# Output projection of a four-layer kernel: bias on GpSimd, four homes for the residual, and turns between the last tiles

## What was changed

The bias of a block is added by GpSimd in one instruction for the whole block, and no longer by the vector engine in four. The residual has a home for each block: two of the four lie at the end of the attention's `pt` tiles, and all are loaded without waiting for a store. The turns of block 0 stand between the tiles of the projection of block 3, and their low parts between the additions of its tiles. ScalarE makes the high parts of block 0 before it scales block 2. What lies on the new homes waits for the last stores (`sh_hi`), and chunk 1 of the shared expert waits for the last addition.

```diff
@@ class Kept(LayerNorm), new
+    def __init__(self, b, src, dst, pairs):
+        LayerNorm.__init__(self, b, src, dst, slots=2, act_scales=True, res=pairs[0])
+        self.pairs = pairs
+        self.loaded = [b.sem(f"ln_loaded{i}") for i in range(NB)]
+    def block(self, i):
+        return self.pairs[i // 2][:, (i % 2) * TT:(i % 2 + 1) * TT, :]
+    def tile(self, i, t):
+        return self.pairs[i // 2][:, (i % 2) * TT + t, :]
+    def load(self, eng, i):
+        eng.dma_start(self.block(i), self.src[:, i * TT:(i + 1) * TT, :]).then_inc(self.loaded[i], DMA)
+    def wait_loaded(self, eng, i):
+        eng.wait_ge(self.loaded[i], DMA)
@@ class Outcome
-        self.ln = LayerNorm(b, src, dst, slots=2, act_scales=True,
-                            res=b.overlay("ln_res", [P, 2 * TT, C], later + 2 * size))
+        self.ln = Kept(b, src, dst, [b.overlay(f"ln_res{n}", [P, 2 * TT, C], at) for n, at in enumerate((later + 2 * size, last_at))])
...
+    def add_bias(self, pool, i):
+        if i == 0:
+            pool.wait_ge(self.ow.bias_loaded, DMA)
+        self.ln.wait_loaded(pool, i)
+        rows = self.ln.block(i)
+        pool.tensor_tensor(rows, rows, self.ow.bias[:, :].rearrange("p (o c) -> p o c", o=1).to_broadcast([P, TT, C]), ALU.add)\
+            .then_inc(self.biased, 1)
+
+    def project(self, pe, i, after=None):
...
             mm.then_inc(self.done, 1)
+            if after:
+                after(t)
-    def add(self, dve, i):
-        for t in range(TT):
+    def add(self, dve, i, tiles=range(TT)):
+        for t in tiles:
             if t == 0:
-                dve.wait_ge(self.ow.bias_loaded, DMA)
-                dve.wait_ge(self.ln.loaded, (i + 1) * DMA)
-            tile = self.ln.tile(i, t)
-            dve.tensor_tensor(tile, tile, self.ow.bias[:, :], ALU.add).then_inc(self.biased, 1)
-        for t in range(TT):
-            dve.wait_ge(self.biased, i * TT + t + 1)
+                dve.wait_ge(self.biased, i + 1)
             dve.wait_ge(self.done, i * TT + t + 1)
             self.ln.add(dve, i, t, self.bank[t][:, :])
@@ attend
+        last_at = b.next_at() - 2 * TT * C * 4
@@ attend, sync
                     out.ln.load(sp, 0)
+                    out.ln.load(sp, 1)
...
             store(UNITS - 1, 1)
+            sp.wait_ge(pv_done, UNITS * NS)
+            out.ln.load(sp, 2)
+            out.ln.load(sp, 3)
             out.load(sp, 2, pv_done)
-            out.ln.load(sp, 1)
             out.load(sp, 3, pv_done)
@@ attend, tensor
-            for i in range(NB):
+            for i in range(NB - 1):
                 out.project(pe, i)
@@ attend, vector
             out.add(dve, 2)
-            out.add(dve, 3)
@@ experts, on_sync
         out.ln.store(sp, 0)
-        out.ln.load(sp, 2)
+        sp.wait_ge(out.ln.stored, DMA)
         stage(0)
...
         out.ln.store(sp, 1)
-        out.ln.load(sp, 3)
+        sp.wait_ge(out.ln.stored, 2 * DMA)
@@ experts, on_gpsimd
         out.ln.prepare(pool)
+        out.add_bias(pool, 0)
+        out.add_bias(pool, 1)
         out.ln.root(pool, 0)
+        out.add_bias(pool, 2)
         out.ln.root(pool, 1)
         pool.wait_ge(sw_hi, 1)
         pool.tensor_tensor(sg_lo[:, :, 0:INNER], raw_gu[:, 0], f32(sg_hi[:, :, 0:INNER]), ALU.subtract).then_inc(sw_lo, 1)
         pool.wait_ge(sw_hi, 2)
         pool.wait_ge(sw_lo, 1)
         pool.tensor_tensor(sg_lo[:, :, INNER:], raw_router[:, :, :], f32(sg_hi[:, :, INNER:]), ALU.subtract).then_inc(sw_lo, 1)
+        out.add_bias(pool, 3)
         pool.wait_ge(sw_hi, 3)
         pool.wait_ge(sw_lo, 2)
+        out.ln.root(pool, 2)
         pool.tensor_tensor(su_lo[:, :, :], raw_gu[:, 1], f32(su_hi[:, :, :]), ALU.subtract).then_inc(sw_lo, 1)
-        out.ln.root(pool, 2)
         out.ln.root(pool, 3)
@@ experts, on_scalar
+            if c == 0:
+                act.wait_ge(out.ln.stored, (NB - 1 + TT) * DMA)
             act.activation(sh_hi[0:rows, i % SHB, m, :], sh[0:rows, s, :], ACT.Copy).then_inc(sh_hi_ready, 1)
...
         act.activation(su_hi[:, :, :], raw_gu[:, 1], ACT.Copy).then_inc(sw_hi, 1)
+        x_high(0)
         out.scale(act, 2)
         act.wait_ge(raw_d_loaded, DMA)
         act.activation(sd_hi[:, :, :], raw_d[:, :, :], ACT.Copy).then_inc(sw_hi, 1)
-        x_high(0)
         out.scale(act, 3)
@@ experts, on_tensor
+            if c == 1:
+                pe.wait_ge(out.ln.added, NT)
...
-        pe.wait_ge(small_loaded, DMA)
-        for k in range(KT):
-            turn(0, k)
+        def turn_first(t):
+            if t == 0:
+                pe.wait_ge(small_loaded, DMA)
+            elif t < TT - 1:
+                turn(0, 2 * t - 2)
+                turn(0, 2 * t - 1)
+
         pe.wait_ge(freed, UNITS * 2 * 2)
-        pe.wait_ge(out.ln.added, NT)
+        out.project(pe, NB - 1, turn_first)
@@ experts, on_vector
-        x_low(0)
+        out.add(dve, NB - 1, (0, 1))
+        x_low(0, (0, 1))
+        out.add(dve, NB - 1, (2,))
+        x_low(0, (2, 3))
+        out.add(dve, NB - 1, (3,))
```

More of the change, by code:

```diff
@@ L147, in rows @@
         return bass.ds((i % self.slots) * TT + t if self.slots > 1 else t, count)
+    def block(self, i):
+        return self.res[:, self.rows(i, 0, TT), :]
     def tile(self, i, t):
@@ L157, in load @@
         eng.dma_start(self.res[:, self.rows(i, 0, TT), :], self.src[:, bass.ds(i * TT, TT), :]).then_inc(self.loaded, DMA)
+    def wait_loaded(self, eng, i):
+        eng.wait_ge(self.loaded, (i + 1) * DMA)
     def last(self, i):
@@ L169, in store @@
         alone(eng)
-        eng.dma_start(self.dst[:, bass.ds(i * TT, TT), :], self.res[:, self.rows(i, 0, TT), :]).then_inc(self.stored, DMA)
+        eng.dma_start(self.dst[:, bass.ds(i * TT, TT), :], self.block(i)).then_inc(self.stored, DMA)
     def finish(self, eng):
@@ L181, in add @@
         if t == 0:
-            dve.wait_ge(self.loaded, (i + 1) * DMA)
+            self.wait_loaded(dve, i)
         dve.tensor_tensor(tile, term, tile, ALU.add).then_inc(self.added, 1)
@@ L1531, in low, with block, wait_loaded, __init__ @@
             .then_inc(self.lo_ready, 1)
+class Kept(LayerNorm):
+    def __init__(self, b, src, dst, pairs):
+        LayerNorm.__init__(self, b, src, dst, slots=2, act_scales=True, res=pairs[0])
+        self.pairs = pairs
+        self.loaded = [b.sem(f"ln_loaded{i}") for i in range(NB)]
+    def block(self, i):
+        return self.pairs[i // 2][:, (i % 2) * TT:(i % 2 + 1) * TT, :]
[3 more added lines that the diff above has]
+        eng.dma_start(self.block(i), self.src[:, i * TT:(i + 1) * TT, :]).then_inc(self.loaded[i], DMA)
+    def wait_loaded(self, eng, i):
+        eng.wait_ge(self.loaded[i], DMA)
 class Outcome:
-    def __init__(self, b, src, dst, o_in, o_stored, ow, mx, last_bank, freed):
+    def __init__(self, b, src, dst, o_in, o_stored, ow, mx, last_bank, last_at, freed):
         size = KT * TB * 4
@@ L1581, in low @@
                 .then_inc(self.lo_ready, 1)
-    def project(self, pe, i):
+    def add_bias(self, pool, i):
[6 more added lines that the diff above has]
+    def project(self, pe, i, after=None):
         if i == 0:
@@ L1651, in attend @@
         PER_UNIT = len(narrow.pieces) // UNITS
-        out = Outcome(b, src, dst, o_out, o_stored, ow, mx, st[0], ((UNITS - 2) * NS, (UNITS - 1) * NS))
+        out = Outcome(b, src, dst, o_out, o_stored, ow, mx, st[0], last_at, ((UNITS - 2) * NS, (UNITS - 1) * NS))
         banks = [num, mx.bank[0]], [den, mx.bank[1]], [mx.bank[2], st[0]], [st[1], st[2]]
@@ L2529, in on_vector, with x_low @@
     def on_vector(dve):
-        def x_low(i):
-            for k in range(KT):
+        def x_low(i, ks=range(KT)):
+            for k in ks:
                 dve.wait_ge(x_hi_ready, i * KT + k + 1)
```

## What the kernel has to compute

```python
out = jnp.einsum('bhqk,bhkd->bqhd', attn, v).reshape(b, t, c)
return out @ out_w.T + out_b                      # attention's output projection
...
x = _layernorm(x + _L1_attn_ref(x, qkv_w, qkv_b, out_w, out_b))
# fourth layer, on flat = x
g = flat @ shared_gate.T
u = flat @ shared_up.T
shared_out = jax.nn.sigmoid(g) * u @ shared_down.T
logits = flat @ router_w.T                        # softmax, top 2 of 8 experts, routed experts in bf16
...
x = _layernorm(x + shared_out + routed)
```

## The kernel as it stood

| what | value |
|---|---|
| time, median of 3 runs | 1641.59 us (1639.93 to 1642.12) |
| time of the profiled execution | 1648.87 us |
| its span | 1647.1 us |
| TensorE busy | 1495.1 us (91%) |
| vector engine busy | 992.3 us (60%) |
| ScalarE busy | 613.8 us (37%) |
| GpSimd busy | 458.0 us (28%) |
| TensorE in the chain that ended last | 25% of the span |

### Its profile

The page is one execution under the profiler, slowest core; times in us unless marked ns, Lnnn a source line. Parts: engine busy times, 40 slices in busy tenths (PEclk is TensorE's granted clock), DMA queues, the critical chain, the costliest instruction groups (busy, mean ns, idle before and its releaser), DMA issues. The chain is left out here.

```text
span 1647.1 us, 22741 instructions
## 1 busy us (share of the span) xinstructions
PE 1495.1 (91%) x7682; PEld 1088.8 (66%) x7696; DVE 992.3 (60%) x1920; ACT 613.8 (37%) x1075; POOL 458.0 (28%) x385
## 2 busy tenths in 40 slices
PE   6999839999999999999589989999999897897996
PEld 4778628778888888888477774444444366675554
DVE  4877848765554554552232477777787376556664
ACT  4333234542431441341122114555555635331544
POOL 0333323321440440341223221221212214102770
PEclk9999959999999999999799998999999898999999
DMA  5111064631430420330444776666663546812336
GB/s 179 64 40 52 28 237 141 211 110 39 149 93 0 164 91 25 114 91 7 147 172 174 223 221 152 185 185 184 185 168 113 199 177 230 307 48 100 103 97 221
DMA packets 105180, 223.38 MB, mean 136 GB/s; under 512 B 9280, under 2 KB 35264, under 8 KB 104192
## 3 DMA queue, kind: packets, MB, share of 16 engines
q1 hardware_dynamic: 101344, 211.96, 39.7%
q0 software_dynamic: 3744, 10.23, 2.0%
HBM read 157.54 MB, written 64.36 MB: 135 GB/s over the span
## 5 line engine op out<-in xcount | busy, mean ns | idle before, releaser
L881 POOL TENSOR_TENSOR ff_w_lo<-ff_raw,ff_w_hi 128x1024 fp32r<-128x1024 f32 x64 | 153.6, 2400 | 233.5 <-ACT ff_w_hi L915 233.5
L1759 ACT ACTIVATE at_pt<-at_st 128x512 f32<-128x512 f32 (+3 forms) x384 | 164.3, 497 | 142.2 <-PE at_st L1791 141.2
L1097 DVE TENSOR_TENSOR ff_h_lo<-ff_hf,ff_h_hi 128x512 f32 (+1 forms) x64 | 148.5, 2321 | 54.8 <-ACT ff_h_hi L929 54.6
L1791 PE MATMUL at_st<-mx_qp,mx_kp 98*128 98x512 f32 (+3 forms) x288 | 104.7, 396 | 15.1 <-ACT at_pt L1759 10.6
L915 ACT ACTIVATE ff_w_hi<-ff_raw 128x1024 fp32r<-128x1024 f32 x64 | 68.0, 1062 | 123.6 <-PE ff_up L116 119.4
L1791 PEld LDWEIGHTS at_st<-mx_qp,mx_kp 98*128 98x128 f32 x288 | 54.9, 198 | 73.9 <-issue 35.1
L114 PE MATMUL ff_gate<-ff_x_hi,ff_w_lo 128*128 128x512 f32 x256 | 100.7, 393 | 1.5 <-ACT ff_x_hi L909 1.5
L115 PE MATMUL ff_gate<-ff_x_lo,ff_w_hi 128*128 128x512 f32 x256 | 100.6, 393 | 0.0
L116 PE MATMUL ff_gate<-ff_x_hi,ff_w_hi 128*128 128x512 f32 x256 | 100.5, 393 | 0.0
L114 PE MATMUL ff_dn<-ff_down_hi,ff_h_lo 128*128 128x512 f32 x256 | 100.2, 391 | 0.0
L114 PE MATMUL ff_up<-ff_x_hi,ff_w_lo 128*128 128x512 f32 x256 | 99.8, 390 | 0.0
(11 more groups left out here) (448 smaller groups left out, 3646.0 us busy)
## 6 DMA issues: line engine op xcount, KB each, us to landing
ff_raw<-in_Wug SPq DMA_DIRECT2D x64, 512.0 KB, 3.6
at_raw<-in_expert_gu SPq DMA_DIRECT2D x16, 704.0 KB, 11.9
mx_qp<-q_hi SPq DMA_DIRECT2D x12, 512.0 KB, 5.6
mx_kp<-k_hi SPq DMA_DIRECT2D x12, 512.0 KB, 10.8
at_raw<-in_expert_d SPq DMA_DIRECT2D x8, 768.0 KB, 14.3
expert_gu_bf<-at_cast SPq DMA_DIRECT2D x16, 352.0 KB, 11.3
ex_e_gu<-expert_gu_bf SPq DMA_DIRECT2D x8, 704.0 KB, 8.3
tm_raw_x<-in_xT SPq DMA_DIRECT2D x4, 1024.0 KB, 6.5
```

The costliest lines, as they stand in the source:

```text
L881: pool.tensor_tensor(w[j][1][:, :, :, :], raw[:, j], f32(w[j][0][:, :, :, :]), ALU.subtract)\
L1097: dve.tensor_tensor(h_lo[:, bass.ds(n + j, 1), :], hf[:, j:j + 1, :], f32(h_hi[:, bass.ds(n + j, 1), :]), ALU.subtract).then_inc(h_lo_read ...
L1759: act.activation(pt[:, s % PT, h, off:TB], st[(s * HG + h) % ST][:, off:TB], ACT.Exp, scale=SCALE).then_inc(exp_done, 1)
L1791: pe.matmul(st[(s * HG + h) % ST][:, off:TB], kp[j][0:ROWS, h, kt * P:(kt + 1) * P], qp[j][0:ROWS, h, qc * TB + off:(qc + 1) * TB], start= ...
```

## Timing with the edit

The kernel now needs 0.62% more time.

The changed kernel takes 1653.66 us (median of 10 runs, 1647.05 to 1657.44) against 1642.41 us of the kernel before in the same session (10 runs): ratio 1.0062, 95% interval 1.0043 to 1.0080. It is slower, by some 10 us. The prediction said slower, 1645.0 us, with a range of 1638 to 1650 us: the direction holds, the time lies outside.

The account below looks back on a forecast made before the run. TensorE was taken to bound the stretch, until GpSimd's last roots and the reload limit it. With 7.5 and 3 us gone and 3.7, 2, 6 and 2.7 added, given as about 3.4 us slower, it predicted 1645.0 us, range 1638 to 1650.

Parts of the forecast that it names:

- the end is set by the reload behind GpSimd's last roots, not by TensorE: Behind the last projection tile, TensorE arrives near 1392 us and waits some 6 us for turned rows landing near 1397.5 to 1400.
- GpSimd adds a block's bias in about 4.5 us: Bias of a whole block on GpSimd, 2048 columns: about 4.5 us, priced from 3.23 us for 1408 and 3.48 for 1536.
- The roots of block 2: On GpSimd behind the fourth bias: 2.4 us, needed by the vector engine's statistics of block 3.
- the fourth bias comes at about 1369.5 us: GpSimd's bias for the last block stands behind the router's and gate's low parts, so at about 1369.5 us.
- the first low part at 1375: Vector engine's first low part at 1375 us, not 1382, leaving TensorE idle some 3.7 us before the third turn.
- the last roots come between 1 us earlier and 1.5 us later: The last tile's roots on GpSimd, from which sd_lo, cast and reload start, come 1 us earlier to 1.5 us later.
- The last projection tile: The output projection's last tile, put behind block 0's turns, ends at about 1380 to 1382 us.
- the vector engine's bias and additions fill TensorE's gap before the change: Before the change, TensorE idles 7.50 us between second and third turn while the vector engine does the last block's bias and additions.
- 7.5 and 3 us gone: TensorE's idle time before the third turn, 7.5 us, and 3 us more disappear with the change.
- 3.7, 2, 6 and 2.7 us added: New TensorE losses: 3.7 us idle at the third turn, 2 us of clock, 6 us reload wait, 2.7 us of clock.
- the halved clock behind the reload: TensorE's wait for the reload halves its clock once more, worth 2.7 us by the first gap.

## Afterwards

### Why the prediction was right in direction and wrong in size

**Main cause.** The change makes the last tile of the output projection, and with it the last layer norm roots on GpSimd, later: the low part of the down matrix, which GpSimd makes behind those roots, starts 63.6 us after the start of the projection and not 54.9. A cast and the reload of the next block's rows from DRAM hang on it, TensorE waits 6.95 us for them, and block 2's first turn comes 9.2 us later (0.56% of the time; the runs measured 0.62%, with an interval of 0.43 to 0.80%). Three parts of the change feed this one chain. With the turns of block 0 put back behind the whole projection, and its high and low parts with them, the ratio to the kernel before fell from 1.0062 to 1.0002 and block 2's first turn came 7.1 us earlier. With the attention rows loaded ahead of the residual the ratio was 1.0015 and the gain 6.6 us; with the bias put back on the vector engine, 1.0015 and 3.4 us. They are not additive, since they delay the same chain.

**That the end is set by the reload behind GpSimd's last roots, not by TensorE: right.** The prediction named this limit and expected some 6 us of waiting; 6.95 us were measured. With the cast and the reload moved ahead of the roots, that wait vanished and 4.1 us came back. It was not the only one: a second chain through the vector engine, held by the same late GpSimd instructions, ended 4 us before it.

**That GpSimd adds a block's bias in about 4.5 us: right**, 4.59 to 4.62 us. The roots of block 2, put at 2.4 us, took 1.95.

**That the fourth bias comes at about 1369.5 us, and the first low part at 1375: this is the step that failed.** Counted from the start of the projection, the bias was to end at 40.6 us and ended at 46.3; the first low part was to come at 46.1 us and came at 51.1. One of these 5.7 us was in the rows of before: the low parts of gate and router end at 1365.9 us there, so that a bias of 4.6 us ends at 1370.5. The other 4.7 us came through the gate's high part on ScalarE, which the low parts and the bias follow, and which the prediction took as coming when it came before. It came at 36.7 us for 31.9, since the attention rows of block 2 were there at 19.9 us and not 11.3, and block 1's additions, roots and scaling follow them. 5.6 of the 8.6 us by which these rows were late come from the 2 MB of residual that are now loaded ahead of them, and some 2.7 us from the division ahead of the loads, which GpSimd's bias holds: each part was gone in the run that loaded the attention rows first, and in the one that added the bias on the vector engine. The diff showed the order; its price was not put in the sum. With the attention rows loaded first the gate's high part came at 30.3 us, and all behind it 6 to 7 us earlier. The Trainium skill, "DMA: Bandwidth & Descriptors", section "Queues, rings and completion order", says that each transfer engine takes descriptors in ring order; this trace agrees, as the rows landed 10.2 us after they were issued behind two transfers of 1 MB, and 5.6 us after where they were issued first.

**That the last roots come between 1 us earlier and 1.5 us later: wrong, by the same step and by one more.** The last projection tile was to end 51.1 to 53.1 us after the start and ended at 57.8, as the split, which puts block 0's turns between the tiles of the last projection, has it wait for the late third turn. And the four roots could not start before block 2 was scaled, which the new order on ScalarE puts behind the high parts: the trace shows 5.93 us of GpSimd's idle time, of which only 2.0 us cost anything, as giving the last block's roots tiles of their own showed. Together they led to a low part of the down matrix 8.7 us later.

**That the vector engine's bias and additions fill TensorE's gap before the change: read in part.** It was busy, but had first stood idle for 3.61 us for the residual of block 3. The change lifted this wait, and the fourth bias on GpSimd put another in its place: the first addition of block 3 came at 46.4 us before and 46.3 us after.

**The sum.** Its terms, 7.5 and 3 us gone and 3.7, 2, 6 and 2.7 us added, make 3.9 us and not the 3.4 that the time was worked out with. What TensorE lost in their place is below. The cost of a clock fall is an estimate: half of the time for which TensorE was busy at the lower level (5.9 us before; 3.4, 4.4 and 2.7 us after).

| what TensorE lost, us | before | expected | after |
|---|---|---|---|
| wait in the projection, and the clock behind it | 0.9, none | nothing | 2.1, 1.7 |
| idle at the third turn, and the clock behind it | 7.5, 3.0 | 3.7, 2 | 5.2, 2.2 |
| wait for the router's logits | none | nothing | 0.8 |
| wait for the reload, and the clock behind it | none | 6, 2.7 | 7.0, 1.4 |

The difference of the two measured columns is 9.0 us, which is the delay of block 2's first turn (9.2). The row that was put at nothing, the projection, is the largest miss, 2.9 us net. It is no cause of its own: in two runs that kept the split and the same wait of 2.15 us the clock stayed up in the projection, TensorE idled 6.86 us at the third turn, and that turn came at 51.84 and 51.85 us, as with the change (51.84). What sets it is the late first low part, and with it the chain through GpSimd.

The direction was forecast by a mechanism that held. But most of the forecast loss was the halved clock behind the reload, which was put at twice its size; the reload itself was to land between 1 us earlier and 1.5 us later than before, and landed 7.9 us later.

### What to carry to other kernels

Filling a gap on the busiest engine is worth nothing if what is moved behind the filler feeds a serial chain elsewhere: here TensorE's gap at the turns of block 0 shrank from 7.5 to 5.2 us, and the projection's last tile, moved behind them, held up GpSimd, a reload and TensorE again. When a wait on a store is lifted so that loads can be issued early, look at what they now stand in front of in the queue: 2 MB of residual, needed later, delayed attention rows needed at once by 5.6 us. And follow every semaphore of the moved instructions to where it is waited for, also the waits that only protect a small tile's reuse.

### What the runs showed of the hardware

The vector engine's `tensor_tensor` instructions with both inputs in SBUF were held while a GpSimd bias of 4.6 us ran. Beside a bias the division took 3.46 us instead of 0.69, and the four low parts of a block 3.34 instead of 2.50. Where two biases ran in a row, one low part got in between them and the next was held for the whole of the second: 6.89 us for the four. Those with an input in PSUM were not held (additions 0.66 to 0.69 us, also beside the low parts that GpSimd makes), nor were the reciprocals, which ran beside the first biases in 3.39 us for four, as before. The Trainium skill, "SBUF — State Buffer", section "Who interferes with whom", names the rule: a vector instruction with two SBUF inputs contends with a GpSimd instruction that reads SBUF; these numbers agree. Small `tensor_scalar` instructions of 32 to 39 columns were held as well, 3.01 us for about 0.24, beside a GpSimd instruction of 3.50 us. The cost of moving work to GpSimd is thus not only its own time, 4.6 us for a block where the vector engine takes 2.5, but also what it stops on the engine that it was to relieve.

Waits of one length were not always followed by a fall of TensorE's clock: behind 2.10 us of idle time in the projection it fell from 2.4 to 1.2 GHz, and behind 2.14 to 2.15 us at the same place it did not, in three runs of variants.
